# Score products of two head chunks in turn on the two halves of the array's rows, with stacks loaded in halves

## The chip, the cores and the metric

One core of a Trainium2 chip. The metric is the device time of one execution in microseconds, here the median of the runs; a profile of one more execution is read beside it.

## What is computed

A gated cross-attention layer, then a gated mixture-of-experts layer, over 8 batches of 256 tokens with 512 features. Cut to what matters:

```python
# attention: 32 query heads of 16 features, 8 key/value heads, 4 query heads share one
q = layernorm(x) @ Wq.T + bq ; k = ctx @ Wk.T + bk ; v = ctx @ Wv.T + bv
scores = einsum('bgrqd,bgkd->bgrqk', q, k) / sqrt(16)
scores = where(causal_mask, -inf, scores); scores = where(padding_mask, -inf, scores)
out = einsum('bgrqk,bgkd->bgrqd', softmax(scores), v)
x = x + tanh(g_xattn) * (out @ Wo.T + bo)
# experts: the two best of 8 by sigmoid(x @ gate.T) + expert_bias, and a shared expert
x = x + tanh(g_ffn) * moe(layernorm(x))
```

## The kernel before

All engines' streams are written out by hand, with semaphores between them. A first phase does attention, the shared expert and the routing; a second phase (expert_phase, untouched) runs the eight experts.

The first phase works through a batch in 32 units. The 8 key/value heads are four chunks c of two heads. A chunk's queries and keys stand as a stack of 50 rows: high, low and again high parts of 16 features each (so that rounded products add up to full precision), a pad row and a row for the maximum. Chunks with even c stand on partitions 0 to 49, those with odd c on 64 to 113 (`stack`), so the products of a chunk use one half of the array's rows. Unit u takes head g = u // 4 of chunk c = g // 2 and one of four combinations of a query tile and a pair of query heads.

The softmax is made in two passes. `pass1` (TensorE, L897) makes the scores of a unit with queries on partitions, two products of 256 columns into one of two PSUM tiles (ps1); VectorE takes the maximum (L796). After a chunk's eight units the maxima are transposed (item MT), negated (mrow), and a DMA puts them into the stack's row 49 (`max_row`). `pass2` (L915), 14 units later (LAG), makes the scores with keys on partitions, the maximum taken off by row 49, one product of 512 columns into one of two tiles (ps2); ScalarE takes the exponential (L590) into one of eight slots. `pv` (L931) multiplies four units' exponentials with the values, ScalarE copies the result out (`values_out`), `store_a` writes it to DRAM. Behind the last value product of a batch stands a chain: `load_sums` (unit 18 of the next batch), the reciprocal on VectorE (unit 21), `store_r`, `load_r` (unit 22), and the normalising products on VectorE (units 26 and 27).

Between the passes stand items at fixed units: for the next batch T0, T1, K, Q0 to Q3, V0, V1 at units 11 to 22; MT0 to MT2 at 8, 16, 24; for the batch before MT3 at 0 and the output projection W0, W1 at 29, 30; for the one before that X0, X1 at 1, 2, the shared expert H0, H1 at 4, 5, the gate G at 6, D0, D1 at 8, 9. An item is a group of products on TensorE into one of two PSUM tiles (psm), often a copy on ScalarE (the high part) and a subtraction on VectorE (the low part). Each engine works in order. TensorE in a unit: pass 1, items, pass 2, value products, MT. VectorE in a unit: maximum, other steps, items, routing steps. ScalarE in a unit: items, other steps, the exponential. Batches 2 to 6 run in a loop.

Pass 1 of unit u waits for the maximum of unit u-2, pass 2 of unit v for the exponential of v-2, so each has one unit of lead over the engine that empties its tile.

SP issues nearly all DMAs in one queue: `load_stack` for a batch's chunks at units 22 and 30 of the batch before (chunks 0, 1) and 6 and 14 of its own (2, 3), seven DMAs each; `store_q` at units 15, 17, 19, 21 writes the new queries from one of two tiles (q_sg); ScalarE's Q item waits for the store of two items before (L572). Behind the load at unit 14 stand `store_q` of Q0, `store_a`, `max_row`, `store_q` of Q1 and `load_sums`.

Of the kernel before, what the change touches and what calls it, by code (L numbers as in the profile page):

```python
# [14 lines left out]
P = 128  # L15
B = 8
# [56 lines left out]
def attention_phase(nc, y_d, xb_d, sc_d, gates, ident_b, w13, room, early, x, ctxT, bc_mask, bc_maskT, pad_mask, g_xattn, g_ffn, WqT, bq, WkT, bk, WvT, bv, WoT, bo,  # L73
# [3 lines left out]
    with ExitStack() as ctx:  # L77
# [120 lines left out]
        s_stk = [sem(f"s_stk{c}") for c in range(CH)]  # L198
# [91 lines left out]
        def _(sp):  # L290
# [33 lines left out]
            def load_stack(nb, c):  # L324

                ready((s_p2, nb * UNITS - UNITS + 8 * c + 8), (s_qw[c % 2], nb * 32 + 16 * (c // 2) + 16),
                      (s_kw, nb * 16 + 16))
                qs, ks = stack(qst, c), stack(kst, c)
                qv = q_d[nb, c].rearrange("(s d) w q -> w d s q", d=HD)
                kv = k_d[nb, 32 * c:32 * c + 32].rearrange("(s d) w q -> w d s q", d=HD)  # L330
                for row, w in ((0, hi), (HD, lo), (2 * HD, hi)):
                    sp.dma_start(f(qs[row:row + HD]), qv[w]).then_inc(s_stk[c], 16)
                for row, w in ((0, hi), (HD, hi), (2 * HD, lo)):
                    sp.dma_start(f(ks[row:row + HD]), kv[w]).then_inc(s_stk[c], 16)
                sp.dma_start(f(ks[ROW_PAD:ROW_PAD + 1]), pad_d[bass.ds(nb, 1)].unsqueeze(1).broadcast_to([1, 2, L]))\
                  .then_inc(s_stk[c], 16)

            def max_row(b, c, idx):
                ready((s_free, idx[f"MT{c}"] + 1))
                sp.dma_start(f(stack(qst, c)[ROW_MAX:ROW_MAX + 1]), f(mrow[:, c % 2, :])).then_inc(s_max, 16)  # L340

            def store_a(b, c):
                ready((s_aev, b * G + 2 * c + 2))
                sp.dma_start(a_d[b].rearrange("(w j) r (c q) -> (j r) w c q", w=2, c=CH)[:, :, c, :],
                             a_sb[:, c % 2]).then_inc(s_aw[c % 2], 16)

            def load_sums(b):
                for i in range(2):
                    ready((s_aw[i], b * 32 + 32))
                sp.dma_start(den[:, :], a_d[b, :, HD, :]).then_inc(s_den, 16)  # L350
                sp.dma_start(a_dn[:, :, :].rearrange("p c q -> p (c q)"), a_d[b, :, 0:HD, :]).then_inc(s_ar, 16)
# [94 lines left out]
            for s, n in ((s_kw, 16 * B), (s_rw, 16 * B),  # L446
                         (s_qw[0], 32 * B), (s_qw[1], 32 * B), (s_aw[0], 32 * B), (s_aw[1], 32 * B)):
# [4 lines left out]
        def _(pool):  # L452
# [25 lines left out]
            def values(b, c, idx):  # L478

                waits = [(s_pv, b * G - G + 2 * c + 2)]  # L480
# [55 lines left out]
        def _(act):  # L536
# [56 lines left out]
            def values_out(b, g):  # L593
                act.wait_ge(s_pv, b * G + g + 1)
                wait(act, s_aw[(g // 2) % 2], b * 32 + 16 * (g // 4))
# [40 lines left out]
        def _(dve):  # L636
# [88 lines left out]
            def item(name, b, n, par):  # L725
# [19 lines left out]
                elif name[:2] == "MT":  # L745
                    dve.wait_ge(s_item, n + 1)

                    wait(dve, s_max, b * 64 + 16 * (k - 1))
# [93 lines left out]
        def _(pe):  # L842
# [54 lines left out]
            def pass1(b, u, masked):  # L897

                g, w = u // 4, u % 4
                c, t, hp = g // 2, w // 2, w % 2  # L900
                if u % 8 == 0:
                    pe.wait_ge(s_stk[c], (b * 7 + 7) * 16)
                wait(pe, s_mx, b * UNITS + u - 1)
                qs, ks = stack(qst, c), stack(kst, c)
                o = ps1[u % 2]
# [321 lines left out]
```

## Time and profile before

| | us |
|---|---|
| median of 3 runs | 886.9 (884.0 to 895.67) |
| the profiled execution | 889.16 |
| its span, first to last instruction | 887.1 |
| TensorE busy | 754.9 |
| VectorE busy | 463.9 |
| ScalarE busy | 296.1 |
| GpSimd busy | 83.2 |

In the rows PE is TensorE's products, PEld its weight loads, DVE VectorE, ACT ScalarE, POOL GpSimd, SPq the queue of SyncE. A row of the timeline gives start, duration, engine, line, operation, tiles and shapes, the number of instructions merged into it, and in brackets the idle time before it and what ended it. Products are pipelined and their ends modelled, so distances between starts are the better measure. PEclk is the granted clock as a share of 2.4 GHz.

### The profile page before, as it was taken

The numbers are of one execution on the slowest core, as the hardware profiler recorded it, in microseconds if no ns is written. First come the engines' busy times: TensorE is split into PE (matmuls) and PEld (weight loads), VectorE is DVE, ScalarE is ACT, GpSimd is POOL, SyncE is SP. The second block draws the span as 40 slices with busy tenths as digits, with TensorE's granted clock in tenths as the row PEclk, the third lists the DMA queues.
The fourth block names the chain that finished last, engine by engine and source line by source line (L and its number), as shares of the span: only waits on it lengthen the run. The fifth ranks groups of instructions, "written<-read, shape, count | busy, mean of one in ns | idle before, by whom it ended". The sixth has DMA issues, their size and how long they took to land. (4 is left out here: it accounts for less than half of the span.)

```text
span 887.1 us, 15010 instructions
## 1 busy us (share of the span) xinstructions
PE 754.9 (85%) x4513; PEld 499.0 (56%) x4513; DVE 463.9 (52%) x1043; ACT 296.1 (33%) x603; POOL 83.2 (9%) x113
## 2 busy tenths in 40 slices
PE   0559997999699699879969988989917799999998
PEld 0546665667477476657747655756606344444443
DVE  4156655655467466465545746464313355555554
ACT  1113544324244343332334333243301233333332
POOL 6010030201021021010102100010012000000000
PEclk9956969868899797987889897867857799999999
DMA  6972645334534533642353463240145021111111
GB/s 181 273 174 60 141 104 133 96 83 109 89 99 130 108 103 92 136 115 58 99 103 97 105 132 67 59 122 25 60 98 102 30 61 54 54 55 54 51 59 53
DMA packets 65200, 84.86 MB, mean 96 GB/s; under 512 B 15176, under 2 KB 43664, under 8 KB 64912
## 3 DMA queue, kind: packets, MB, share of 16 engines
q1 hardware_dynamic: 61008, 77.58, 35.1%
q0 software_dynamic: 2304, 6.29, 3.8%
q10 hardware_dynamic: 1856, 0.57, 0.3%
q8 instruction: 19, 0.31, 0.1%
q14 instruction: 13, 0.11, 0.0%
HBM read 60.75 MB, written 29.70 MB: 102 GB/s over the span
## 5 line engine op out<-in xcount | busy, mean ns | idle before, releaser
L590 ACT ACTIVATE probs<-ps 128x512 f32<-128x512 f32 x256 | 147.3, 598 | 178.2 <-PE ps L928 176.4
L796 DVE TENSOR_REDUCE mx<-ps 128x2 f32<-128x512 f32 x256 | 172.9, 685 | 38.9 <-PE ps L908 38.5
L908 PE MATMUL ps<-kst,qst 49*128 49x256 f32 x512 | 132.9, 346 | 44.5 <-DVE mx L796 42.2
L908 PEld LDWEIGHTS ps<-kst,qst 49*128 49x128 f32 x512 | 96.5, 215 | 92.4 <-DVE mx L796 60.5
L1075 PE MATMUL ps_h<-w,c_hi 128*128 128x512 bf16 x512 | 133.1, 384 | 5.2 <-PEq L77 5.2
L928 PE MATMUL ps<-qst,kst 50*128 50x512 f32 x256 | 119.7, 488 | 2.0 <-DMA qst<-mrow 1.3
L1126 DVE SCALAR_TENSOR_TENSOR hid<-ps_h,sc_in,up 128x256 bf16<-128x256 f32 x128 | 61.9, 484 | 87.5 <-ACT up L1116 86.5
L1116 ACT ACTIVATE up<-ps_h,sc_in 128x256 f32<-128x256 f32 x128 | 60.7, 474 | 120.5 <-PE ps_h L1075 120.5
L1075 PEld LDWEIGHTS ps_h<-w,c_hi 128*128 128x128 bf16 x512 | 50.0, 99 | 68.0 <-issue 10.7
L941 PE MATMUL psa<-probs,v_st 128*32 128x256 f32 x1024 | 79.1, 432 | 1.2 <-ACT probs L590 1.2
L1093 PE MATMUL ps_o<-probs,hidT 128*128 128x512 bf16 x256 | 76.2, 380 | 0.8 <-DVE hidT L1132 0.8
L928 PEld LDWEIGHTS ps<-qst,kst 50*128 50x128 f32 x256 | 49.5, 203 | 29.9 <-issue 18.2
L848 PE MATMUL psm<-Wo_hi,a_hi 128*128 128x512 f32 x64 | 33.7, 526 | 26.8 <-DVE a_lo L818 25.8
L941 PEld LDWEIGHTS psa<-probs,v_st 128*32 128x32 f32 x1024 | 28.7, 117 | 36.6 <-issue 23.9
L1082 PEld LDWEIGHTS ps_t<-ident_b,hid 128*128 128x128 bf16 x256 | 25.1, 98 | 30.2
L848 PE MATMUL psm<-x_hi,S_hi 128*128 128x256 f32 x128 | 39.7, 310 | 2.0 <-DVE x_lo L758 2.0
L848 PE MATMUL psm<-x_hi,Wq_hi 128*128 128x256 f32 x128 | 40.2, 314 | 1.2 <-DVE x_lo L730 1.2
L738 DVE SCALAR_TENSOR_TENSOR q_sg<-psm,bq_c,q_sg 128x256 fp32r<-128x256 f32 x32 | 15.5, 483 | 47.3 <-ACT q_sg L573 47.3
L813 DVE TENSOR_TENSOR a_dn<-a_dn,a_lo 128x512 f32<-128x512 f32 x16 | 10.9, 687 | 52.2 <-DMA a_lo<-r_d 52.2
L573 ACT ACTIVATE q_sg<-psm,bq_c 128x256 fp32r<-128x256 f32 x32 | 15.1, 473 | 68.3 <-PE psm L848 55.8
L848 PE MATMUL psm<-x_lo,S_hi 128*128 128x256 f32 x128 | 37.9, 296 | 0.0
L848 PE MATMUL psm<-x_hi,S_lo 128*128 128x256 f32 x128 | 37.8, 295 | 0.0
(137 smaller groups left out, 1195.8 us busy)
## 6 DMA issues: line engine op xcount, KB each, us to landing
qst<-q_d SPq DMA_DIRECT2D x96, 128.0 KB
q_d<-q_sg SPq DMA_DIRECT2D x32, 256.0 KB, 2.4
a_d<-a_sb SPq DMA_DIRECT2D x32, 256.0 KB, 2.2
x_in<-in_x SPq DMA_DIRECT2D x8, 512.0 KB, 3.8
c_raw<-in_ctxT SPq DMA_DIRECT2D x8, 512.0 KB, 4.6
w<-in_w13T POOLq DMA_DIRECT2D x8, 512.0 KB, 15.4
x<-in_x SPq DMA_DIRECT2D x8, 512.0 KB, 3.4
a_dn<-a_d SPq DMA_DIRECT2D x8, 512.0 KB
```

The lines of the kernel that those rows point to most:

```text
L590: act.activation(probs[:, v % 8, :], ps2[v % 2][:, :, :].rearrange("p h q -> p (h q)"), ACT.Exp, scale=HD ** -0.5).then_inc(s_exp, 1)
L738: dve.scalar_tensor_tensor(q_sg[:, k % 2, lo, :], m[:, 0:L], bq_c[:, k:k + 1], q_sg[:, k % 2, hi, :].bitcast(F32), ALU.add, ALU.subtract). ...
L796: dve.tensor_reduce(mx[:, c % 2, h:h + 2, w // 2], ps1[u % 2][:, :, :], AX_X, ALU.max)\
L848: last = pe.matmul(outp, a[i][c], w[j][c], start=(c == 0 and i == j), stop=(c == n - 1 and i == lo))
L908: last = pe.matmul(o[:, i, :], qs[0:ROW_MAX, h, t * P:t * P + P], ks[0:ROW_MAX, g % 2, :], start=(i == 0 or not masked), stop=not masked)
L928: pe.matmul(o[:, :, :], ks[0:STACK, g % 2, kc * P:kc * P + P], qs[0:STACK, h:h + 2, :], start=not masked, stop=True).then_inc(s_p2, 1)
L941: last = pe.matmul(o[32 * j:32 * j + 32, 0:L], v_st[:, kc, g, :], probs[:, slot, (j % 2) * L:(j % 2) * L + L], start=(kc == 0), stop=(kc = ...
L1075: last = pe.matmul(o, xb[:, t, c, :], w13[:, e, c, :], start=(c == 0), stop=(c == DC - 1))
L1082: last = pe.transpose(ps_t[k % 2][:, c, :], hid[:, k % 2, c * P:c * P + P], ident_b[:, :])
L1093: last = pe.matmul(ps_o[t][:, :], hidT[:, k % 2, c, :], w2[:, e, c, :], start=(e == 0 and c == 0), stop=(e == E - 1 and c == HC - 1))
L1116: act.activation(up[:, k % 2, :], ps_h[k % 4][:, 0, :], ACT.Silu, scale=sc[:, t, e:e + 1]) .then_inc(s_sl, 1)
L1126: dve.scalar_tensor_tensor(hid[:, k % 2, :], ps_h[k % 4][:, 1, :], sc[:, t, e:e + 1], up[:, k % 2, :], ALU.mult, ALU.mult).then_inc(s_hid, 1)
```

## The change

`pass1` and `pass2` are called in even units only, for a pair of units that is the same combination of two chunks: even c on the lower half of the array's rows, odd c on the upper. Pass 1 makes four products in the order lower, upper, lower, upper, each half into its own PSUM tile; pass 2 one product for each half. A pair waits until both tiles have been read, where a unit waited for its own. VectorE's and ScalarE's order stays; a unit's maximum goes to another place of mx. A group of eight units m now covers one head of each of two chunks, so the stacks are loaded by heads: a load brings half of the columns of both chunks' stacks, in 14 DMAs, and waits for the stores of both. `max_row` and `store_a` issue two DMAs each where they issued one. `values` waits for the value products of the last group that reads the chunk pair, two groups later for even c.

```diff
-            def load_stack(nb, c):
-                ready((s_p2, nb * UNITS - UNITS + 8 * c + 8), (s_qw[c % 2], nb * 32 + 16 * (c // 2) + 16),
-                      (s_kw, nb * 16 + 16))
-                qs, ks = stack(qst, c), stack(kst, c)
-                qv = q_d[nb, c].rearrange("(s d) w q -> w d s q", d=HD)
-                kv = k_d[nb, 32 * c:32 * c + 32].rearrange("(s d) w q -> w d s q", d=HD)
-                for row, w in ((0, hi), (HD, lo), (2 * HD, hi)):
-                    sp.dma_start(f(qs[row:row + HD]), qv[w]).then_inc(s_stk[c], 16)
-                for row, w in ((0, hi), (HD, hi), (2 * HD, lo)):
-                    sp.dma_start(f(ks[row:row + HD]), kv[w]).then_inc(s_stk[c], 16)
-                sp.dma_start(f(ks[ROW_PAD:ROW_PAD + 1]), pad_d[bass.ds(nb, 1)].unsqueeze(1).broadcast_to([1, 2, L]))\
-                  .then_inc(s_stk[c], 16)
+            def load_stack(nb, m):
+                p, gg = m // 2, m % 2
+                ready((s_p2, nb * UNITS - UNITS + 8 * m + 8), (s_qw[0], nb * 32 + 16 * p + 16),
+                      (s_qw[1], nb * 32 + 16 * p + 16), (s_kw, nb * 16 + 16))
+                for side in range(2):
+                    c = 2 * p + side
+                    qs, ks = stack(qst, c), stack(kst, c)
+                    qv = q_d[nb, c].rearrange("(s d) w q -> w d s q", d=HD)
+                    for row, w in ((0, hi), (HD, lo), (2 * HD, hi)):
+                        sp.dma_start(f(qs[row:row + HD, R * gg:R * gg + R]), qv[w][:, R * gg:R * gg + R])\
+                          .then_inc(s_stk[m], 16)
+                    k0 = 32 * c + HD * gg
+                    for row, w in ((0, hi), (HD, hi), (2 * HD, lo)):
+                        sp.dma_start(f(ks[row:row + HD, gg]), k_d[nb, k0:k0 + HD, w]).then_inc(s_stk[m], 16)
+                    sp.dma_start(f(ks[ROW_PAD:ROW_PAD + 1, gg]), pad_d[bass.ds(nb, 1)]).then_inc(s_stk[m], 16)
...
-                waits = [(s_pv, b * G - G + 2 * c + 2)]
+                waits = [(s_pv, b * G - G + 4 * (c // 2) + 4)]
...
-                        g, w = u // 4, u % 4
-                        c = g // 2
+                        m, w, side = u // 8, u // 2 % 4, u % 2
                         dve.wait_ge(s_p1, b * UNITS + u + 1)
-                        h = R * (g % 2) + 2 * (w % 2)
-                        dve.tensor_reduce(mx[:, c % 2, h:h + 2, w // 2], ps1[u % 2][:, :, :], AX_X, ALU.max)\
+                        h = R * side + 2 * (w % 2)
+                        dve.tensor_reduce(mx[:, m % 2, h:h + 2, w // 2], ps1[side][:, :, :], AX_X, ALU.max)\
                             .then_inc(s_mx, 1)
...
             def pass1(b, u, masked):
-                g, w = u // 4, u % 4
-                c, t, hp = g // 2, w // 2, w % 2
+                m, w = u // 8, u // 2 % 4
+                p, gg, t, hp = m // 2, m % 2, w // 2, w % 2
                 if u % 8 == 0:
-                    pe.wait_ge(s_stk[c], (b * 7 + 7) * 16)
-                wait(pe, s_mx, b * UNITS + u - 1)
+                    pe.wait_ge(s_stk[m], (b * 14 + 14) * 16)
+                wait(pe, s_mx, b * UNITS + u)
+                last = [None, None]
                 for i in range(2):
-                    h = R * (g % 2) + 2 * hp + i
-                    last = pe.matmul(o[:, i, :], qs[0:ROW_MAX, h, t * P:t * P + P], ks[0:ROW_MAX, g % 2, :],
-                              start=(i == 0 or not masked), stop=not masked)
+                    for side in range(2):
+                        qs, ks = stack(qst, 2 * p + side), stack(kst, 2 * p + side)
+                        h = R * gg + 2 * hp + i
+                        last[side] = pe.matmul(ps1[side][:, i, :], qs[0:ROW_MAX, h, t * P:t * P + P], ks[0:ROW_MAX, gg, :],
+                                               start=(i == 0 or not masked), stop=not masked)
+                        if i == 1 and not masked:
+                            last[side].then_inc(s_p1, 1)
...
             def pass2(b, v, masked):
...
                 if v % 8 == 0:
-                    pe.wait_ge(s_max, (b * CH + c + 1) * 16)
-                wait(pe, s_exp, b * UNITS + v - 1)
+                    pe.wait_ge(s_max, (b * CH + m + 1) * 32)
+                wait(pe, s_exp, b * UNITS + v)
...
+                for side in range(2):
+                    qs, ks = stack(qst, 2 * p + side), stack(kst, 2 * p + side)
+                    pe.matmul(ps2[side][:, :, :], ks[0:STACK, gg, kc * P:kc * P + P], qs[0:STACK, h:h + 2, :],
+                              start=not masked, stop=True).then_inc(s_p2, 1)
...
-                        if attn:
+                        if attn and u % 2 == 0:
                             pass1(b, u, masked)
...
-                        if attn if v >= 0 else prev:
+                        if v % 2 == 0 and (attn if v >= 0 else prev):
                             pass2(b if v >= 0 else b - 1, v % UNITS, masked)
```

## Rows read from the trace of the kernel before

**Rows 1.** The page's first part: busy us (share of the span) xinstructions.

```profile
PE 754.9 (85%) x4513; PEld 499.0 (56%) x4513; DVE 463.9 (52%) x1043; ACT 296.1 (33%) x603; POOL 83.2 (9%) x113
```

**Rows 2.** Windows, one batch: stretch, us, busy by engine, PEclk, DMA share, GB/s.

```profile
232.65:276.80 44.15, 41.42 (x256) 29.83 (x256) 29.48 (x64) 17.54 (x38) 5.83 (x8) 0.89 0.39 96
276.80:290.80 14.00, 14.00 (x112) 10.66 (x111) 10.15 (x23) 6.58 (x14) 2.53 (x2) 1.00 0.57 135
290.80:304.25 13.45, 8.82 (x73) 5.71 (x72) 4.67 (x11) 3.64 (x7) 0.24 (x1) 0.86 0.72 136
```

**Rows 3.** Timeline of VectorE: start, us, engine line op, tiles, [idle before <-releaser].

```profile
245.89 0.69 DVE L796 TENSOR_REDUCE mx<-ps 128x2 f32<-128x512 f32 x1
...
285.94 0.48 DVE L738 SCALAR_TENSOR_TENSOR q_sg<-psm,bq_c,q_sg 128x256 fp32r<-128x256 f32 x1 [1.05 <-ACT q_sg L573]
286.34 0.68 DVE L796 TENSOR_REDUCE mx<-ps 128x2 f32<-128x512 f32 x1
...
304.25 0.69 DVE L813 TENSOR_TENSOR a_dn<-a_dn,a_lo 128x512 f32<-128x512 f32 x1 [6.39 <-DMA a_lo<-r_d]
```

**Rows 4.** Timeline of SP's queue, the stack load of unit 14 and load_r.

```profile
278.34 1.37 SPq L332 DMA_DIRECT2D qst<-q_d  x3
279.89 1.29 SPq L334 DMA_DIRECT2D kst<-k_d  x3
...
282.25 0.38 SPq L322 DMA_DIRECT2D q_d<-q_sg  x1
...
294.97 0.66 SPq L359 DMA_DIRECT2D a_lo<-r_d  x1
```

**Rows 5.** Timeline of TensorE, two units on one half, from pass 2 to the next item.

```profile
269.64 0.50 PE L928 MATMUL ps<-qst,kst 50*128 50x512 f32 x1
...
270.79 0.66 PE L867 MATMUL psm<-ident,x_n 128*128 128x128 f32 x4
```

**Rows 6.** Timeline of TensorE, the two passes on different halves.

```profile
261.76 0.49 PE L928 MATMUL ps<-qst,kst 50*128 50x512 f32 x1
261.77 0.50 PE L908 MATMUL ps<-kst,qst 49*128 49x256 f32 x2
262.10 0.39 PE L928 MATMUL ps<-qst,kst 50*128 50x512 f32 x1
```

**Rows 7.** Timeline of TensorE: pass 1 of unit 14; Q2's first and last product.

```profile
276.44 0.40 PE L908 MATMUL ps<-kst,qst 49*128 49x256 f32 x2
...
283.62 0.38 PE L848 MATMUL psm<-x_hi,Wq_hi 128*128 128x256 f32 x1
...
285.04 0.28 PE L848 MATMUL psm<-x_hi,Wq_lo 128*128 128x256 f32 x1
```

**Rows 8.** The page's costliest groups: busy us, mean ns | idle before, releaser.

```profile
L590 ACT ACTIVATE probs<-ps 128x512 f32<-128x512 f32 x256 | 147.3, 598 | 178.2 <-PE ps L928 176.4
L796 DVE TENSOR_REDUCE mx<-ps 128x2 f32<-128x512 f32 x256 | 172.9, 685 | 38.9 <-PE ps L908 38.5
```

**Rows 9.** Timeline of TensorE: W1's last product and H0's first.

```profile
243.56 0.39 PE L848 MATMUL psm<-Wo_hi,a_lo 128*128 128x512 f32 x1
...
251.54 0.39 PE L848 MATMUL psm<-x_hi,S_hi 128*128 128x256 f32 x1
```

**Rows 10.** The page's DMA issues: xcount, KB each, us to landing.

```profile
q_d<-q_sg SPq DMA_DIRECT2D x32, 256.0 KB, 2.4
```

**Rows 11.** Timeline of TensorE: the first pass 1 of the kernel.

```profile
56.04 1.22 PE L908 MATMUL ps<-kst,qst 49*128 49x256 f32 x4 [1.36 <-DMA kst<-pad_d]
```

**Rows 12.** Windows around two falls of the granted clock.

```profile
104.84:112.70 7.86, 6.37 (x55) 3.64 (x54) 6.33 (x11) 4.86 (x10) 1.55 (x2) 1.00 0.93 233
112.70:126.36 13.66, 13.66 (x63) 9.26 (x55) 7.99 (x15) 4.87 (x10) 5.09 (x4) 0.50 0.29 69
...
262.89:266.30 3.41, 3.41 (x18) 2.04 (x11) 2.20 (x7) 0.59 (x2) 1.02 (x2) 0.50 0.11 9
```

More of the change, by code:

```diff
@@ L197, in attention_phase @@
         s_qw = [sem(f"s_qw{i}") for i in range(2)]
-        s_stk = [sem(f"s_stk{c}") for c in range(CH)]
+        s_stk = [sem(f"s_stk{m}") for m in range(2 * NT)]
         s_max = sem("s_max")
@@ new lines, in max_row, with store_a @@
+            def max_row(b, m, idx):
+                ready((s_free, idx[f"MT{m}"] + 1))
+                p, gg = m // 2, m % 2
+                for side in range(2):
+                    sp.dma_start(f(stack(qst, 2 * p + side)[ROW_MAX:ROW_MAX + 1, R * gg:R * gg + R]),
+                                 f(mrow[8 * side:8 * side + 8, m % 2, :])).then_inc(s_max, 16)
+            def store_a(b, m):
+                ready((s_aev, b * G + 2 * m + 2))
+                p, gg = m // 2, m % 2
+                for hp in range(2):
+                    sp.dma_start(a_d[b].rearrange("(a h j) r (p s q) -> a h p s (j r) q", a=2, h=2, p=2, s=2)[gg, hp, p],
+                                 a_sb[:, m % 2, hp]).then_inc(s_aw[m % 2], 16)
@@ L746, in item @@
                     dve.wait_ge(s_item, n + 1)
-                    wait(dve, s_max, b * 64 + 16 * (k - 1))
+                    wait(dve, s_max, b * 128 + 32 * (k - 1))
                     dve.tensor_scalar(mrow[:, k % 2, :], m[0:16, 0:P], -1.0, FLOOR, ALU.mult, ALU.min)\
@@ L910, in pass1 @@
                 if masked:
-                    last = pe.matmul(o[:, :, :], ident_b[:, :], mneg[:, t:t + 1, :].broadcast_to([P, 2, L]),
-                                     start=False, stop=True)
-                last.then_inc(s_p1, 1)
+                    for side in range(2):
+                        pe.matmul(ps1[side][:, :, :], ident_b[:, :], mneg[:, t:t + 1, :].broadcast_to([P, 2, L]),
+                                  start=False, stop=True).then_inc(s_p1, 1)
             def pass2(b, v, masked):
-                g, w = v // 4, v % 4
@@ L918, in pass2 @@
[L918 removed]
+                m, w = v // 8, v // 2 % 4
+                p, gg, hp, kc = m // 2, m % 2, w // 2, w % 2
                 if v % 8 == 0:
[L920 to L927 removed]
@@ new lines, in pass2 @@
+                h = R * gg + 2 * hp
+                if masked:
+                    for side in range(2):
+                        pe.matmul(ps2[side][:, :, :], ident_b[:, :], mnegT[:, kc:kc + 1, :].broadcast_to([P, 2, L]),
+                                  start=True, stop=False)
+                for side in range(2):
+                    qs, ks = stack(qst, 2 * p + side), stack(kst, 2 * p + side)
+                    pe.matmul(ps2[side][:, :, :], ks[0:STACK, gg, kc * P:kc * P + P], qs[0:STACK, h:h + 2, :],
+                              start=not masked, stop=True).then_inc(s_p2, 1)
@@ L938, in pv @@
+            def pv(b, n):
+                m, hp = n // 2, n % 2
+                p, gg = m // 2, m % 2
+                pe.wait_ge(s_exp, b * UNITS + 4 * n + 4)
+                if n % 4 == 0:
+                    pe.wait_ge(s_vst, b * CH + 2 * p + 2)
+                wait(pe, s_aev, b * G + n - 1)
+                o = psa[n % 2]
                 for kc in range(NT):
                     for j in range(R):
-                        slot = (4 * g + 2 * (j // 2) + kc) % 8
+                        side = j // 2
+                        g = 2 * (2 * p + side) + gg
+                        slot = (4 * n + 2 * kc + side) % 8
```

29 lines of the change are left out of this document (3 added, 26 removed).

## The prediction

> **What bounds the kernel now.** I read the page's busy shares first [rows 1]: TensorE is busy 85% of the span and no other engine over 52%, which says "TensorE" but not where. So I cut one batch of the steady loop (batches 2 to 6 run there) into three stages with the windows view [rows 2]. Stage A runs from VectorE's first normalising product of unit 26 (232.65) to its K step of unit 13 in the next turn of the loop (276.80): 44.15 us, TensorE busy 41.4. Stage B goes from there to the reciprocal at unit 21 (290.80): 14.00 us, TensorE busy for all of it. Stage C, 13.45 us, has TensorE busy 8.8 only. The reader is to see why in the timelines of VectorE and of SP's queue [rows 3, 4]: the reciprocal feeds store_r and load_r, load_r is issued at 294.97, and VectorE has idled 6.39 us by 304.25, when that transfer has landed. C is a chain of DMAs from the reciprocal on; faster TensorE work inside it ends in the same wait. So what the change is worth is decided in A and B, 58 of 71.6 us.
>
> **What the change gives on TensorE.** Two units with both products on one array half, nothing else between, run from 269.64 to 270.79, 1.15 us [rows 5]: four groups at about 0.24 and some 0.1 at each change of array shape. Where the two passes happen to stand on different halves, the trace already shows the overlap [rows 6]: a pass-2 product and both products of a unit's pass 1 (0.24 + 0.24) start at 261.76 and 261.77, and the next pass-2 product starts 0.34 us later. So a pair after the change costs about 0.24 + 0.24 + 0.1 = 0.58 and saves 0.57 us. Below: nothing, if two halves fed by four weight loads run one after the other; [rows 6] are the nearest and exclude most of that. I take 0.57 on TensorE, 13 pairs per batch outside C: 7.4 us, if nothing waits.
>
> **What it adds: a wait.** Pass 1 of unit u waited for the maximum of unit u-2; a pair now waits for the maxima of both units before it. VectorE's order isn't touched: the maximum of the even unit, then that unit's item, then the maximum of the odd unit. An item needs its products to end, a ScalarE copy, a VectorE subtraction. So the next pair waits for the item of the even unit just before it. Behind that wait on TensorE stand all later items, pass 2 and the value products; ScalarE and VectorE wait for those.
>
> Stage B is four pairs with a Q item in the even unit (14, 16, 18, 20). A Q's twelve products start 1.42 us apart from first to last (Q2, 283.62 and 285.04) [rows 7]. VectorE's subtraction starts 0.90 after that last start, with ScalarE's copy of 0.47 in between, and the next maximum 1.30 after it [rows 3]; a maximum takes 0.69 [rows 8]: with the hand-over 2.04 us until pass 1 may go. A pair is 0.32 (pass 1 and the change of shape) + 1.42 + 2.04 = 3.78 us. Q0 has two routing steps of VectorE in front of the maximum (4.0) and Q1 those and the max-row copy (4.15). What else TensorE has to do after the Q item (pass 2, and in two of the pairs a set of value products) fits into the 2.04. From pass 1 of unit 14 to the reciprocal I get 4.0 + 4.15 + 3.78 + (0.32 + 1.42 + 1.30 + 0.60) = 15.6 us, against 14.36 now (from 276.44 [rows 7] to 290.80). Stage B loses 1.2 us instead of gaining 2.3.
>
> Stage A has nine pairs. Six (28, 4, 6, 8, 10, 12) have a long item in the odd unit or a G, which covers the wait: 6 x 0.57 = 3.4 us gained at most. I take 2.2, since the pair at 12 still waits about 0.85 for the maximum of unit 11 (behind the D1 item, a normalisation and routing steps) and D0 still starts no earlier than its low part is there. The other three (30, 0, 2) carry W1, MT3 and X1 with little behind them. There I walk from the last W1 product, t = 243.56, to the first H0 product, 251.54, 7.98 us now [rows 9]. After: W1's VectorE items let the maximum of 31 start at t + 2.33 (245.89, as now); pass 1 of 0 and 1 at 3.07; maximum 0 at 3.65, max-row copy 4.25, normalisation 4.45, maximum 1 at 4.9; pass 1 of 2 and 3 at 5.6; X1 at 6.0 to 6.7; two ScalarE copies of a 128x512 tile, 0.6 each as the exponential of that shape is [rows 8], to 7.9; subtraction, maximum 3 at 8.55; pass 1 of 4 and 5 at 9.25; H0 at 9.65. That is 1.7 later. Stage A nets -2.2 + 1.7 = -0.5 us.
>
> **What it adds: DMAs on SP's queue.** A stack load becomes 14 issues in place of 7 (56 in place of 28 per batch), the max row and the store of the value sums two in place of one each. The seven of unit 14 take from 278.34 to the next store_q at 282.25, 3.9 us; an issue's price hardly goes with size (three of the key transfers cost what three of the larger query transfers cost) [rows 4]. So 14 take 7.5, with 3.6 us more in front of store_q of Q0. Below: half, if a half-sized one issued in half the time; the nearest rows speak for the full price. Q2's ScalarE copy waits for that store, since q_sg has two buffers. Counted from pass 1 of unit 14: the store issues at 0.25 + 1.54 + 7.5 = 9.3, lands 2.4 later [rows 10] at 11.7; Q2's products would let ScalarE go at 4.0 + 4.15 + 0.32 + 1.42 + 0.4 = 10.3. So Q2 waits 1.4 us, between 0 and 1.5, and with it stage B. The later issues (two stores, two max rows, store_q of Q1, the load of the sums at about 13.8) stay ahead of their users: the sums land about 16, the reciprocal comes at 15.6 + 1.4 = 17.0. Stack loads at units 22, 30 and 6 have 7 us or more before the first use, stage C's chain is issued ahead of its stack load, and the bytes are the same; these cost nothing while the wait for load_r stands, and up to 3.6 us per batch if that cover were gone. In the prologue there is no cover: TensorE waits for the pad row of the first stack now [rows 11], so seven more issues of 0.5 cost 3.6 us once.
>
> **The clock.** In 104.84 to 112.70 the granted clock was 1.00 (2.4 GHz) with TensorE busy 6.37 of 7.86 us; then it was 0.50 (1.2 GHz) for 13.66 us; the shortest such spell is 3.41 us [rows 12]. After the change the stretch from W1 to H0 holds about 6 us of work in 9.65, so a fall before the H items is what the nearest row says; I price it by the shortest spell at half speed, 3.41 / 2 = 1.7 us per batch, in five batches. Ends: 0 and a fall in stage B too (rival 2).
>
> **Sum**, against the profiled execution's own 889.2 (887.1 span and 2.1 outside; 2.3 above the median of the runs): prologue +3.6; stage B (1.2 + 1.4) in seven batches (0 to 6, which prepare a next one) +18.2; stage A -0.5 in five, -2.5; seven pairs of pass 2 in the drain at 0.24, -1.7; clock 5 x 1.7, +8.5. Together +26.1: 915.3, and on the median 886.9 it is **913**.
>
> A rule of the Trainium skill speaks against the change. Its page TensorEngine Tiling (Array Packing), section Performance Considerations (PSUM Bottleneck), says that tiling speeds up the array's work but not the emptying of PSUM, which may then be the limit. The maxima at 0.69 us each agree with that. By that rule alone a pair would be held to its two maxima, 1.4 us, well under the 3.8 above, and the sum would be a gain; it is the order of VectorE's queue, by the rows, that makes a loss.
>
> **Rivals.**
> 1. *The waits cost nothing* (faster). If the odd maximum ran within 0.6 us of the even one everywhere, TensorE's 0.57 would come through: 13 pairs x 0.57 x 7 batches = 52, less 3.6 of the prologue: 886.9 - 48 = 839. For it: TensorE is busy all of stage B. Against it: VectorE is in order, and the item stands between the two maxima. It decides where the item ends before the even unit's pass 1 is read, which no Q, X or W item does.
> 2. *The clock falls in stage B too.* Its work shrinks by 2.3 us of 14.0 while its time grows to 16.6. At 1.2 GHz a Q's products and a pass 1 take twice 1.42 and 0.24, 1.42 + 0.24 = 1.66, of which the chain hides some 0.3: 1.35 us more per pair: 4 x 1.35 x 7 = 38, so 951. Against it: no stage B of the loop shows a fall now. The Trainium skill, TensorE: Matmul & The Clock Gate, section "A second HAM failure mode: psum-queue depth-cycling", tells of a kernel whose short idles between groups of products made the clock go back and forth; no run here shows it yet, since the loop's stage B is at 1.00 [rows 2].
> 3. *The queue hides its issues and the clock holds* (within 2%). Without the 1.4 and the 1.7: +3.6 + 7 x 1.2 - 2.5 - 1.7 = +7.8, 895. For it: issues of 0.4 in place of 0.5 would bring the store of Q0 to its user in time, and all of stage B shows 1.00 now. Against it: a pair of loops through SP and ScalarE that is late by over a microsecond on today's durations.
> 4. *The halves don't overlap* (the change doesn't do what it says). Pass 1 of a pair stays 0.24 longer, on the chain of 13 pairs x 7 batches: 22 more, 935. The overlap in [rows 6] speaks against it.
>
> **Chances.** Forecast 0.38 (its own range 905 to 928), rival 2 0.14, rival 4 0.08, rival 3 0.32, rival 1 0.08. Two per cent is about what a measurement of this kernel can tell from no change: faster 0.08, within 0.32, slower 0.60. The range leaves out rival 1 and the upper part of rival 2, and reaches below rival 3 for a stage A that keeps all its 3.4: 886 to 948.
>
> **What would show it.** Right: TensorE idles before pass 1, released by VectorE's maximum, about 1.7 us after Q2 and Q3 where nothing is idle now; 15 to 17 us from K to the reciprocal; ScalarE's Q2 copy waiting for the store of q_sg; 14 issues of some 0.45 in a row; the first pass 1 at about 59.7; stage C still near 13.5 with its wait on load_r; a granted clock under 1.00 before H0. The two products of a pair must start within 0.1 us of each other, or rival 4 is right. Wrong: stage B under 14 us, or a stage C that grows, which I have not priced.

## The result, and the profile after

The changed kernel takes **955.7 us** (median of ten runs, 948.5 to 962.71) against 887.96 for the kernel before in the same series (881.16 to 895.67): a ratio of 1.0771, with an interval of 1.0729 to 1.0813. It is slower, as forecast, but by 7.7% and not by 3%. The profiled execution takes 959.96, with a span of 957.9. Medians here count every run, while ratios and their intervals leave out runs that were over 1.5% above the fastest of the same kernel.

First the page: its busy shares, which answer to [rows 1], and one of its groups (out<-in xcount | busy, mean ns of one | idle time of the engine before them, and what ended most of it).

```profile
PE 716.9 (75%) x4513; PEld 456.8 (48%) x4513; DVE 459.3 (48%) x1043; ACT 292.5 (31%) x603; POOL 83.5 (9%) x113
...
L916 PE MATMUL ps<-kst,qst 49*128 49x256 f32 x512 | 78.9, 394 | 133.2 <-DVE mx L803 129.9
```

TensorE is busy 38.0 us less than before, so the change did what it says. But TensorE now idles 133.2 us ahead of pass 1, nearly all of it released by VectorE's maximum, and ScalarE idles 65.9 us ahead of the Q copies, released by a store of the queries. The view of all waits (us in total, times, longest) has both; first for the kernel before:

```profile
PE ps L908 <- DVE mx L796: 42.2, 13, 7.0
ACT q_sg L573 <- DMA q_d<-q_sg: 12.5, 2, 12.3
DVE rden L806 <- DMA den<-a_d: 7.4, 1, 7.4
```

and for the changed one:

```profile
PE ps L916 <- DVE mx L803: 129.9, 81, 6.1
ACT q_sg L581 <- DMA q_d<-q_sg: 65.9, 13, 12.7
DVE rden L813 <- DMA den<-a_d: 25.0, 5, 15.5
PE ps L939 <- DMA qst<-mrow: 12.6, 3, 5.9
```

Three of these wait for DMAs: for a store of queries, for the load of the sums, and for a max row. The windows of one loop turn, cut into the stages A, B and C as in [rows 2]:

```profile
259.40:306.20 46.80, 40.72 (x260) 28.12 (x260) 29.58 (x63) 17.54 (x38) 5.84 (x7) 0.82 0.28 79
306.20:327.20 21.00, 13.77 (x120) 10.15 (x117) 9.44 (x23) 6.92 (x15) 2.78 (x3) 1.00 0.39 104
327.20:341.90 14.70, 8.83 (x63) 5.22 (x61) 4.48 (x10) 3.05 (x6) 0.00 (x0) 0.62 0.57 136
```

Stage B is the stage that changed: 21.00 us where it was 14.00, with TensorE busy 13.77 of them. Over the loop's five turns it is 20.2 to 21.0 us. The granted clock is 1.00 in this turn and 0.89 to 0.92 in the other four, of which this is one:

```profile
389.25:409.40 20.15, 15.11 (x119) 10.59 (x115) 8.76 (x22) 6.92 (x15) 2.79 (x3) 0.91 0.38 106
```

TensorE is busy some 1.4 us more at the lower clock, and the stage isn't longer for it: its length is waiting and not a slower TensorE.

The DMA issues show what the waits hang on (xcount, KB each, median us from issue to landing). In the kernel before, the store of the value sums landed in 2.2 us:

```profile
a_d<-a_sb SPq DMA_DIRECT2D x32, 256.0 KB, 2.2
```

In the changed kernel no landing is given for it, and the store of the queries, which the change doesn't touch, lands in 5.1 us where it took 2.4 [rows 10]:

```profile
q_d<-q_sg SPq DMA_DIRECT2D x32, 256.0 KB, 5.1
a_d<-a_sb SPq DMA_DIRECT2D x64, 128.0 KB
```

The timeline of SP's queue in stage B of the changed kernel shows who stands where:

```profile
316.04 0.37 SPq L322 DMA_DIRECT2D q_d<-q_sg  x1
316.72 1.43 SPq L352 DMA_DIRECT2D a_d<-a_sb  x2
318.33 1.43 SPq L345 DMA_DIRECT2D qst<-mrow  x2
320.09 0.38 SPq L322 DMA_DIRECT2D q_d<-q_sg  x1
320.81 0.39 SPq L381 DMA_DIRECT2D sc_d<-sc  x1
324.77 0.72 SPq L358 DMA_DIRECT2D den<-a_d  x1
```

The load of the sums (L358) may go when the two stores of L352 have landed; it goes at 324.77, 6.6 us after the second one was issued (316.72 + 1.43 = 318.15). In the middle of that time, with the stores and two max rows of 4 KB on the way, the window shows the DMA engines 0.13 busy at 34 GB/s:

```profile
318.50:320.50 2.00, 0.81 (x10) 0.59 (x7) 1.27 (x3) 1.08 (x3) 0.00 (x0) 1.00 0.13 34
```

0.13 of 16 engines is about two of them. At 34 GB/s, by an estimate from this window, the 256 KB of the two stores take 7.7 us, and they are on the way for about that long. The store of Q1's queries is issued at 320.09, behind them, and ScalarE's copy of Q3, which needs its tile, shows when it lands (timeline of ScalarE, Q2's copy and Q3's):

```profile
318.13 0.47 ACT L581 ACTIVATE q_sg<-psm,bq_c 128x256 fp32r<-128x256 f32 x1 [4.14 <-DMA q_d<-q_sg]
325.33 0.47 ACT L581 ACTIVATE q_sg<-psm,bq_c 128x256 fp32r<-128x256 f32 x1 [5.75 <-DMA q_d<-q_sg]
```

That is 5.2 us from issue to landing. The last pass 1 of the stage follows from it: the pairs of pass 1 come at 310.04, 315.03, 319.78 and 326.98, and the last step is 7.2 us.

### The profile page after: what moved, and what is told of

Its sections match the earlier page's. It is cut to its first block and busy times, and to the rows that moved or that the text cites. A ratio compares the mean times of both kernels' runs of the same rounds, so it can differ in the third digit from the quotient of the medians.

```text
span 957.9 us, 15456 instructions
## 1 busy us (share of the span) xinstructions
PE 716.9 (75%) x4513; PEld 456.8 (48%) x4513; DVE 459.3 (48%) x1043; ACT 292.5 (31%) x603; POOL 83.5 (9%) x113
## 5 line engine op out<-in xcount | busy, mean ns | idle before, releaser
L916 PE MATMUL ps<-kst,qst 49*128 49x256 f32 x512 | 78.9, 394 | 133.2 <-DVE mx L803 129.9
L916 PEld LDWEIGHTS ps<-kst,qst 49*128 49x128 f32 x512 | 48.4, 233 | 188.5 <-DVE mx L803 156.2
L956 PE MATMUL psa<-probs,v_st 128*32 128x256 f32 x1024 | 90.7, 485 | 1.4 <-ACT probs L598 1.4
L939 PE MATMUL ps<-qst,kst 50*128 50x512 f32 x256 | 72.2, 560 | 13.9 <-DMA qst<-mrow 12.6
L956 PEld LDWEIGHTS psa<-probs,v_st 128*32 128x32 f32 x1024 | 31.2, 128 | 39.4 <-issue 30.6
L581 ACT ACTIVATE q_sg<-psm,bq_c 128x256 fp32r<-128x256 f32 x32 | 15.2, 474 | 111.3 <-DMA q_d<-q_sg 65.9
L492 POOL COPY v_st<-v_tmp 128x64 f32<-128x64 f32 x32 | 8.2, 262 | 457.6 <-PE psa L956 423.2
L939 PEld LDWEIGHTS ps<-qst,kst 50*128 50x128 f32 x256 | 29.5, 227 | 31.2 <-DMA qst<-mrow 13.3
L855 PE MATMUL psm<-x_hi,Wq_lo 128*128 128x256 f32 x128 | 38.7, 302 | 0.0
L855 PE MATMUL psm<-x_lo,Wq_hi 128*128 128x256 f32 x128 | 38.6, 301 | 0.0
```

The source lines that it names most:

```text
L855: last = pe.matmul(outp, a[i][c], w[j][c], start=(c == 0 and i == j), stop=(c == n - 1 and i == lo))
L916: last[side] = pe.matmul(ps1[side][:, i, :], qs[0:ROW_MAX, h, t * P:t * P + P], ks[0:ROW_MAX, gg, :], start=(i == 0 or not masked), stop=n ...
L939: pe.matmul(ps2[side][:, :, :], ks[0:STACK, gg, kc * P:kc * P + P], qs[0:STACK, h:h + 2, :], start=not masked, stop=True).then_inc(s_p2, 1)
L956: last = pe.matmul(o[32 * j:32 * j + 32, 0:L], v_st[:, kc, g, :], probs[:, slot, (j % 2) * L:(j % 2) * L + L], start=(kc == 0), stop=(kc = ...
```

## The experiments

Two theories stood after the comparison. **V**: the order of VectorE's queue; a pair waits behind the item between its two maxima. **S**: the new shape of the store of the value sums, which keeps two DMA engines busy and delays the store of queries, the max row and the load of the sums behind it. The third suspect is the number of issues on SP's queue. The kernels undo or add one of them each, or two where that is said. All ratios are to the kernel before, run on the same chip.

**1. The store cut another way.** The changed kernel with one edit: the two DMAs of `store_a` are cut by the side (64 partitions) and no longer by the head pair, so that the outermost step of each is its 64 rows and not the two sides. Bytes and issues are the same.

```diff
-for hp in range(2):
-    sp.dma_start(a_d[b].rearrange("(a h j) r (p s q) -> a h p s (j r) q", a=2, h=2, p=2, s=2)[gg, hp, p],
-                 a_sb[:, m % 2, hp]).then_inc(s_aw[m % 2], 16)
+for s in range(2):
+    sp.dma_start(a_d[b].rearrange("(a h j) r (p s q) -> a p s (j r) h q", a=2, h=2, p=2, s=2)[gg, p, s],
+                 a_sb[64 * s:64 * s + 64, m % 2]).then_inc(s_aw[m % 2], 16)
```

> The changed kernel with one edit: store_a's two DMAs are cut by side (64 rows of two 1 KB pieces each) in place of by pair of heads (2 groups of 64 rows). Same bytes, same two issues. Theory S (the store spreads over few of the 16 DMA engines, so it and what is queued behind it land late): stage B (K step to reciprocal) falls from 20 to 21 us to about 17, stage C from about 15 to 13.6, and the time from 956 to 915 to 925. Rival Q (it is the number of issues on SP's queue): the number is the same, so the time stays at 950 to 958. Rival V (it is the order of VectorE's queue alone): no change either.

Measured: **913.07** (911.2 to 918.58), ratio 1.0282 [1.0238, 1.0326]. One edit takes back 42.6 us of the 67.7 that were lost. Its DMA issues:

```profile
q_d<-q_sg SPq DMA_DIRECT2D x32, 256.0 KB, 2.1
a_d<-a_sb SPq DMA_DIRECT2D x64, 128.0 KB, 2.6
```

Its waits over the whole span:

```profile
PE ps L916 <- DVE mx L803: 130.6, 74, 10.8
ACT q_sg L581 <- DMA q_d<-q_sg: 25.2, 6, 12.9
DVE rden L813 <- DMA den<-a_d: 6.7, 1, 6.7
```

And the window of stage B of a turn:

```profile
295.20:311.60 16.40, 13.57 (x119) 9.95 (x115) 10.53 (x23) 6.87 (x15) 2.79 (x3) 1.00 0.42 125
```

The store lands in 2.6 us, the store of queries in 2.1 again, the sums wait once (6.7, as before's 7.4), and stage B is 16.4 (16.3 to 17.5 over the loop). S is shown. The wait for the maximum stays what it was (130.6): that is the part that V has to explain.

**2. Both maxima first.** The changed kernel, the store as it was changed; VectorE takes the two maxima of a pair together in the even unit, ahead of that unit's item.

```diff
-if attn:
-    m, w, side = u // 8, u // 2 % 4, u % 2
-    dve.wait_ge(s_p1, b * UNITS + u + 1)
+for side in range(2) if attn and u % 2 == 0 else ():
+    m, w = u // 8, u // 2 % 4
+    dve.wait_ge(s_p1, b * UNITS + u + side + 1)
```

> The changed kernel with one edit: VectorE takes both maxima of a pair before the even unit's other steps and item. Theory V (the pair waits for the even unit's item, since the odd maximum stands behind it): the waits of 0.7 to 2.2 us before pass 1 after Q0, Q1 and X1 go; stage A falls by 2 to 4 us. With theory S true beside it, stage B stays held by the late store and the late load of the sums, near 19 to 20, and the time is 925 to 940. If V is wrong: 950 to 958. If V is all there is: under 905.

Measured: 949.58 (947.18 to 950.77), 1.0679 [1.0648, 1.071], only 6 us less than the changed kernel. Its waits:

```profile
PE ps L916 <- DVE mx L803: 28.5, 31, 2.5
ACT q_sg L581 <- DMA q_d<-q_sg: 82.2, 15, 13.2
```

And the window of stage B of a turn:

```profile
297.70:319.70 22.00, 14.96 (x121) 11.22 (x120) 8.68 (x23) 6.94 (x15) 2.80 (x3) 0.86 0.38 105
```

The wait for the maximum is gone (28.5 us in place of 129.9) and the time is not: the Q copies wait 82.2 for their stores and stage B is 22.0. While the store is slow, it is the store that ends stage B.

**3. Both edits.**

> The changed kernel with both edits: the store cut by side, and both maxima first. S and V together: stage B 14.5 to 16 us (what is left is the longer queue on SP, about 1 to 2 us at Q2), stage C 13.5, stage A 42 to 44, time 875 to 900. If the number of issues on SP's queue is the main cause (Q): above 930.

Measured: 892.69 (892.14 to 895.93), 1.005 [1.0019, 1.0081]. Its waits:

```profile
PE ps L916 <- DVE mx L803: 27.5, 28, 2.4
ACT q_sg L581 <- DMA q_d<-q_sg: 54.6, 16, 12.7
```

So V is worth 20.4 us where the store is wide (913.1 to 892.7) and 6.1 where it isn't (955.7 to 949.6); the store is worth 42.6 without and 56.9 with V's edit. The two waits cover each other in part. In the profiled executions stage B hardly gains by V's edit: it is 16.2 to 17.2 us, against 16.3 to 17.5 in kernel 1. The gain lies in stage A, 12 us over five turns, and ahead of the first normalising product, 9.5 us (157.34 against 166.85). What is left in stage B goes with the 54.6 us of Q copies behind their stores, the queue's part.

**4. Pairs without halves.** The kernel before; TensorE makes two units of one chunk, on one half of the rows, as a pair with a pair's waits.

```diff
-wait(pe, s_mx, b * UNITS + u - 1)
+wait(pe, s_mx, b * UNITS + u - u % 2)
...
-if attn:
-    pass1(b, u, masked)
+for i in range(2) if attn and u % 2 == 0 else ():
+    pass1(b, u + i, masked)
```

> The kernel before with one edit: TensorE runs two neighbouring units of one chunk as a pair (pass 1 of u and u+1, then the items, then pass 2 of v and v+1), and a pair waits for both maxima and both exponentials before it. Stacks, stores and SP's queue are those of before, and both units use the same half of the array. Theory V: the pair's wait alone makes stage B 15.5 to 17 us in place of 14.0 and the time 900 to 920. If the wait costs nothing: 882 to 892.

Measured: 1003.08 (992.18 to 1003.48), 1.1255 [1.1192, 1.1318], far above what either theory gave. The window of stage B of a turn:

```profile
330.70:356.00 25.30, 23.87 (x107) 16.73 (x108) 8.73 (x23) 6.17 (x13) 0.24 (x1) 0.54 0.36 94
```

25.3 us at a granted clock of 0.54, close to the lower level (1.2 GHz), with TensorE busy 23.87 us on the work that took 14.00 at 2.4 GHz [rows 2]. This is the worst of the five turns; in the other four stage B is 19.9 to 20.3 us at 0.76:

```profile
424.57:444.44 19.87, 17.92 (x105) 12.49 (x104) 9.89 (x22) 6.56 (x15) 2.12 (x2) 0.76 0.47 120
```

The changed kernel's stage B has pair waits too and kept 0.89 to 1.00. The mean granted clock of this run is 0.743, of the changed kernel's 0.815. Over the five turns kernel 4 is 73 us longer than the kernel before, and TensorE is busy 77 us more: what the pair wait costs here is paid in slower products and not in idle time.

**5. Pairs without halves, both maxima first.** Kernel 4 with the edit of kernel 2.

> The kernel before with pairs of one chunk on the same half (as in the run of pairs alone), and both maxima first. If VectorE's order is what made the pairs dear (V), the time falls from 1003 to 890 to 920. If it is the work of the pair itself, which the halves don't share here, and the clock that falls with the idle time, it stays above 940.

Measured: 905.11 as the median of four, from 893.37 to 913.91, too scattered for a ratio; the profiled run, 897.39, has a granted clock of 0.851, near the 0.856 of the kernel before. The one edit of VectorE's order takes back some 100 us of kernel 4. That the order counts is shown a second time, without any of the change's DMAs. But here it acts by the clock, which is at 1.00 in stage B of all five turns; what the wait would cost at an unchanged clock, these two kernels don't tell.

**6. Fourteen issues.** The kernel before, each stack load cut into 14 DMAs as in the change, all else as it was.

```diff
-for row, w in ((0, hi), (HD, lo), (2 * HD, hi)):
-    sp.dma_start(f(qs[row:row + HD]), qv[w]).then_inc(s_stk[c], 16)
...
+for gg in range(2):
+    for row, w in ((0, hi), (HD, lo), (2 * HD, hi)):
+        sp.dma_start(f(qs[row:row + HD, R * gg:R * gg + R]), qv[w][:, R * gg:R * gg + R]).then_inc(s_stk[c], 16)
```

> The kernel before with one edit: each stack load is issued as 14 DMAs of half the size in place of 7 (56 in place of 28 per batch); all else as before. Theory Q: the store of Q0 goes out 3.6 us later, ScalarE's Q2 copy waits 2 to 3 us for it (it had 0.6 to spare), stage B is 16 to 17 us, the first pass 1 comes 3 us later, and the time is 903 to 915. If the queue hides the issues: 885 to 893.

Measured: 915.06 (913.35 to 916.04), 1.0369 [1.0282, 1.0457], 26.8 us more than the 888.31 beside it. The windows of stages B and C of a turn:

```profile
292.50:307.20 14.70, 14.70 (x116) 11.28 (x116) 9.66 (x23) 6.56 (x14) 2.04 (x2) 1.00 0.38 111
307.20:322.30 15.10, 8.15 (x67) 5.11 (x67) 4.49 (x10) 3.64 (x7) 0.24 (x1) 0.81 0.60 137
```

And the Q copies' row in its waits:

```profile
ACT q_sg L575 <- DMA q_d<-q_sg: 37.3, 12, 13.1
```

The price of the issues is real, and it is paid elsewhere than I had it. The Q copies wait three times as long as before (37.3), but TensorE has other work there and stage B stays at 14.5 to 14.6 in four of five turns (15.9 in the first). By place the profiled execution (span 914.0 against 887.1) loses 9.5 us up to the first normalising product (162.48 against 153.02), then over the five turns 11.7 in stage A, 3.8 in B and 6.8 in C, and gains 4.9 behind them. Which wait sets each of these the runs don't tell.

**7. The store in two DMAs of 2 x 64 rows, in the kernel before**, meant to show the cost of S by itself.

```diff
-sp.dma_start(a_d[b].rearrange("(w j) r (c q) -> (j r) w c q", w=2, c=CH)[:, :, c, :],
-             a_sb[:, c % 2]).then_inc(s_aw[c % 2], 16)
+for w in range(2):
+    sp.dma_start(a_d[b].rearrange("(w s j) r (c q) -> w c s (j r) q", w=2, s=2, c=CH)[w, c],
+                 a_sb[:, c % 2, w]).then_inc(s_aw[c % 2], 16)
```

> The kernel before with one edit: the store of the value sums is issued as two DMAs of 2 groups of 64 rows, as the changed kernel has it, in place of one of 128 rows. Theory S: it lands 5 to 7 us after its issue in place of 2.2, the store of Q1 behind it lands late too, stage B is 16 to 18 us in place of 14.0, and the time is 900 to 920. If only the second issue counts (0.7 us): 886 to 892.

Measured: 896.86 (886.9 to 900.51), 1.0181 [1.0091, 1.0271]. No slow store: it lands in 1.9 us, and the load of the sums follows the second of them with no wait (DMA issues, then SP's queue):

```profile
a_d<-a_sb SPq DMA_DIRECT2D x64, 128.0 KB, 1.9
...
291.68 0.89 SPq L345 DMA_DIRECT2D a_d<-a_sb  x2
...
295.07 0.72 SPq L351 DMA_DIRECT2D den<-a_d  x1
```

The experiment missed its aim. The likely reason, read off the layout and not tested: in the kernel before, the two groups of 64 rows follow each other in a_d, so that they are one run of 128 rows; in the change the sides stand beside each other in the columns, and can't be one. The run puts the second issue of the store at 1.8% (0.9 to 2.7), though in its profiled execution (886.9) stage B is 14.0 to 14.2 as before. It says nothing of the shape.

**8. Order within pass 1.** Kernel 3 with the products in the order lower, lower, upper, upper.

```diff
-for i in range(2):
-    for side in range(2):
+for side in range(2):
+    for i in range(2):
```

> The kernel with both edits, and pass 1 of a pair in the order lower, lower, upper, upper in place of lower, upper, lower, upper. If only neighbouring products on different halves overlap, a pair's pass 1 takes 0.36 in place of 0.24 us of TensorE, 0.12 x 128 pairs = 15 us at most, of which the waits hide part: 893 to 905. If the overlap doesn't need the alternation: 890 to 895.

Measured: 895.18 (889.43 to 903.42), 1.0112 [1.0062, 1.0162], beside 892.69 and 1.005 [1.0019, 1.0081] for kernel 3 in another series: 2.5 us by the medians, 0.6% by the ratios, whose intervals overlap. In the timelines of both kernels pass 2, where it follows at once and at the full granted clock, starts 0.33 to 0.35 us after the four products of pass 1. No gain from alternating within pass 1 is shown, and the overlap doesn't need it.

**9. SP's order.** Kernel 3; half of the stack load of unit 14 is issued at unit 13, the store of Q0's queries before the other half, that of Q1's ahead of `store_a` and the max row.

> The kernel with both edits (store cut by side, both maxima first), and SP's queue put in another order around the K and Q items: the first half of the last stack load goes out at unit 13 ahead of the store of K, the second half behind the store of Q0, and the store of Q1 ahead of the stores of the sums and the max rows. Same DMAs. Theory Q (what is left over the kernel before is the longer queue in front of the stores of Q0 and Q1): ScalarE's two waits for them in stage B, 6.5 us with some idle time of its own in it, shrink to under 1 us, stage B falls from 16.3 to 14 to 15, stage C by up to 1 us, and the time from 893 to 868 to 882. If the waits only move to the load of the sums: 885 to 893.

Measured: 886.7 (883.49 to 890.87), 0.9971 [0.9936, 1.0006]. Stage B is 15.7 to 16.9, where 14 to 15 was expected. The Q copies' waits are back to 13.7 us in all, and what is late next is the load of the sums, which now stands further back (VectorE's reciprocal):

```profile
296.09 0.55 DVE L817 RECIPROCAL rden<-den 128x64 f32<-128x64 f32 x1 [3.58 <-DMA den<-a_d]
```

**10. A second order.** Kernel 3; half of the load at unit 13, the other half in two parts behind the stores of Q0's and Q1's queries, the last `store_a` at unit 16 in place of 17, the load of the sums ahead of the max row and the scores, the store of Q3's queries at unit 22.

```diff
+if u == 13 and attn:
+    load_stack(b, 3, (0,))
 if u == 14 and nxt:
     store_k(b + 1, idx)
-if u == 14 and attn:
-    load_stack(b, 3)
+if u == 16 and prev:
+    store_a(b - 1, 3)
+if nxt and u in (15, 17, 19):
+    store_q(b + 1, (u - 15) // 2, idx)
+if u in (15, 17) and attn:
+    load_stack(b, 3, (1,), (u == 15, u == 17))
 if u == 18 and prev:
     load_sums(b - 1)
```

> The kernel with both edits (store cut by side, both maxima first) and a second order of SP's queue: half of the last stack load at unit 13, the store of K, the store of Q0, three more of the load, the last store of the sums, the store of Q1, the rest of the load, the load of the sums, and only then the max rows and the scores; the store of Q3 behind load_r. Same DMAs. Theory Q (the place of the load of the sums in the queue is what holds stage B, and the stores bunched around store_r are what hold stage C): stage B falls from 15.8 to 13 to 14, stage C from 15.0 to 13.5, in seven batches, so the time falls from 887 to 855 to 872. If the wait is set elsewhere (the clock, the DMA engines): 880 to 890.

Measured: **878.99** (874.05 to 883.08, twelve runs), 0.9929 [0.9892, 0.9967]. The windows of a turn:

```profile
380.80:427.10 46.30, 42.28 (x260) 29.77 (x261) 28.86 (x63) 17.75 (x38) 5.69 (x7) 0.79 0.28 81
427.10:440.60 13.50, 13.48 (x118) 10.03 (x117) 8.67 (x23) 6.76 (x15) 2.80 (x3) 1.00 0.55 158
440.60:455.50 14.90, 9.30 (x63) 4.72 (x62) 4.72 (x10) 3.04 (x6) 0.00 (x0) 0.64 0.54 133
```

And its waits:

```profile
PE ps L948 <- DMA qst<-mrow: 31.6, 9, 5.6
PE ps L925 <- DVE mx L812: 24.5, 27, 2.3
ACT q_sg L590 <- DMA q_d<-q_sg: 15.0, 3, 12.1
```

Stage B is 13.5 us with TensorE busy for all of it (13.5 to 14.9 over the loop), less than the 14.00 before, as expected. Stage C was expected at 13.5 and is 13.5 to 15.7, still the chain of DMAs. Most of the gain lies in stage A: 231.5 us over the five turns against 241.5 before, where single turns took 44.2 to 52.0. The max rows, which now stand further back in the queue, hold pass 2 back for 31.6 us, the largest of these waits. The time is above the 855 to 872 that theory Q gave. It is the fastest kernel here, 0.7% under the one before, which is less than the 2% that a measurement tells with ease, though the interval leaves out 1.

**11. The same order in the kernel before**, with the load at unit 14 left whole.

> The kernel before, one half per chunk and seven DMAs per stack load, with the same moves on SP's queue (the last store of the sums at unit 16, the load of the sums ahead of the max rows, the store of Q3 behind load_r). Its stage B is held by TensorE, so only stage C can gain: 0 to 1 us in seven batches, 880 to 889. If the queue's order is worth as much here as with the halves: 865 to 875, and then the halves have no part in it.

Measured: 897.32 (884.62 to 898.89), 1.0112 [1.0029, 1.0194]. It is not faster, and above both expectations; what kernel 10 gains is not the order alone.

## Why the prediction was right in its sign and wrong in its size

The sum of the prediction can be set against the profiled executions by place. The cuts are the first normalising products of each batch in VectorE's timeline (before: 153.02, then 533.59, 598.18, 661.07; after: 175.59, 588.42, 663.47, 731.22; kernel 1: 166.85, 563.41, 630.58, 690.04), and the prediction's terms stand where they belong: the prologue and two stages B before the first, five turns of 2.6 - 0.5 + 1.7 between the next two, the drain ahead of the last.

| us more than before | predicted | after | kernel 1 (store cut by side) |
|---|---|---|---|
| up to the first | +8.8 | +22.6 | +13.8 |
| five loop turns | +19.0 | +32.3 | +16.0 |
| the turn of the last batch | 0 | +10.5 | +2.6 |
| drain | -1.7 | +4.9 | -3.4 |
| rest of the span | 0 | +0.6 | +0.4 |
| sum | +26.1 | +70.8 | +29.4 |

Kernel 1 is the kernel that the prediction described: 913.07 where it says 913, and within about 5 us of it at each place. That the changed kernel is 42.6 us above it is one term. But that the sums of kernel 1 agree so closely is luck, as the five loop turns show when they are cut into stages:

| us more than before, five turns | predicted | after | kernel 1 |
|---|---|---|---|
| stage A, with the clock | +6.0 | -7.8 | -4.7 |
| stage B | +13.0 | +32.8 | +14.0 |
| stage C | 0 | +7.3 | +6.7 |

Stage B of kernel 1 is as forecast; in A and C the prediction is wrong by 10.7 and 6.7 us, in opposite ways, so that little of either shows in the sum.

**The step that failed** is "The later issues (two stores, two max rows, ...) stay ahead of their users: the sums land about 16". I counted the new `store_a` as one more issue and gave it, tacitly, the landing of the old one. It moves the same bytes, but its outermost step has two elements (the sides); the pair of stores took 6.6 us from the second issue to the landing, with 0.13 of the DMA engines busy in the middle of it. The Trainium skill has the rule that I should have weighed: its page DMA: Bandwidth & Descriptors, section Rules for kernel authors, says that the number of DMA engines that a transfer uses is set by the slowest dimension of its access patterns and that an outermost dimension of size c under 16 confines it to c engines at most. By that rule the share is, as an estimate, 2 of 16, 0.125; the trace agrees with 0.13, and kernel 1, whose outermost dimension is 64 rows, with a landing of 2.6 us. What is queued behind such a store is late as well: the store of Q1's queries by some 3 us (5.2 to landing), with it Q3's copy, the last pair of the stage and the reciprocal, at 327.19 where the prediction's 17.0 us from pass 1 of unit 14 (305.85) would have been 322.9.

**A stage C that grows** was named as not priced. It is 14.7 to 16.2 us over the loop, against 13.4 to 14.5. It is so in kernel 1 too (14.5 to 16.6), so it is not the slow store. Kernel 6, with the 14 issues alone, has 14.6 to 15.7, and kernel 5, with pairs and both maxima first but none of the change's DMAs, 14.4 to 15.8; the cause stays open.

**The last batch and the first** had no term at all beside the prologue. The last one's +10.5 goes back to 2.6 with the store, the drain's +4.9 to -3.4. In batch 0 the pairs wait behind each other's maxima from the start, and a max row held pass 2 back for 5.05 us. Kernel 6, with the 14 issues alone, is 9.5 us late at the first normalising product.

**Right: the halves overlap.** In the timeline of TensorE, four products of a pair of pass 1, the pair of pass 2, and what comes next:

```profile
335.35 0.51 PE L916 MATMUL ps<-kst,qst 49*128 49x256 f32 x4 [1.06 <-DVE mx L803]
335.69 0.40 PE L939 MATMUL ps<-qst,kst 50*128 50x512 f32 x2
336.02 1.07 PE L956 MATMUL psa<-probs,v_st 128*32 128x256 f32 x16
```

0.34 and 0.33 us, 0.67 for a pair where two units took 1.15 [rows 5] and 0.58 was forecast. Rival 4 is out. Rival 1 is too: the waits do cost.

**Right: the pair waits behind VectorE's item.** The wait of TensorE ahead of the pair that follows Q1 is 2.22 us:

```profile
315.03 0.50 PE L916 MATMUL ps<-kst,qst 49*128 49x256 f32 x4 [2.22 <-DVE mx L803]
```

The first two steps from pair to pair are 4.2 and 5.0 us (305.85, 310.04, 315.03), where 4.0 and 4.15 were worked out. Kernels 2, 3 and 5 show the cause. In kernel 3, where both maxima stand together, the wait is down to 27.5 us in all, so it was the order of the emptying and not its duration. What isn't shown is that this wait and the queue's add up in stage B, as 1.2 and 1.4 do in the prediction: without the wait (kernel 3) stage B is on average still 2.4 us longer than before, with it (kernel 1) 2.8.

**Right: the queue ahead of Q2.** The 14 DMAs of unit 14 go from 309.06 to the store at 316.04, 7.0 us (7.5 forecast), and Q2's copy starts 12.3 us after pass 1 of unit 14 (11.7 forecast). But by kernel 6 this wait costs stage B some half a microsecond in four of five turns as long as TensorE isn't waiting for the pairs as well.

**Right: the walk from W1 to H0. Wrong: the clock there.** W1's last product and H0's first in the timeline of TensorE:

```profile
270.32 0.39 PE L855 MATMUL psm<-Wo_hi,a_lo 128*128 128x512 f32 x1
...
280.51 0.39 PE L855 MATMUL psm<-x_hi,S_hi 128*128 128x256 f32 x1
```

The window ahead of H0 in this turn, and the whole walk in the next:

```profile
276.00:281.00 5.00, 4.85 (x34) 2.61 (x35) 2.96 (x5) 2.65 (x6) 2.52 (x2) 0.66 0.19 45
...
354.04:363.65 9.61, 6.14 (x61) 3.11 (x59) 7.38 (x14) 5.49 (x11) 5.12 (x6) 1.00 0.26 100
```

The walk is 10.19 us in the first of these turns and 9.5 to 9.7 in the loop's other four, where 9.65 was forecast and 7.98 were before [rows 9]. But the granted clock falls ahead of H0 in that one turn only; in the other four it is 1.00 over the whole walk, with TensorE busy 6.1 to 6.2 us of it. So the clock's term, +8.5 in the sum, all but fails to come, which would be most of the error in stage A. The one turn of [rows 2] was also the shortest stage A of five in the kernel before (44.2 to 52.0 us, at a granted clock of 0.74 to 0.89), so falls of the clock were in the baseline already.

**Rival 2** is out as the cause: stage B of the changed kernel has 0.89 to 1.00 and isn't longer in the turns with the lower clock. The fall that it describes came in kernel 4. **Too dear: the prologue.** VectorE's first maximum stands 1.6 us later (58.5 against 56.9) and not 3.6.

**What stays open.** Why the granted clock of stage B falls to 0.54 to 0.76 in kernel 4 and only to 0.89 to 1.00 in the changed kernel, where TensorE idles longer. Which waits take kernel 6's time in stages A and C and in batch 0. What lengthens stage C. What the queue's order is worth without the other two edits, and what the wait for the maxima costs with that order: neither was run.

## What to carry to other kernels

When a change reshapes a transfer, price its landing by the shape that it gets, its outermost dimension first, and not by its bytes and issues; then list what stands behind it in its queue and who waits for that. A faster TensorE can gain nothing where its next pair waits for two tiles that another engine empties with an item in between: pair the emptying too, ahead of the items. Here all three together (store, maxima, queue) turn 7.7% slower into 0.7% faster; the store alone (913.07) or the maxima alone (949.58) leaves another wait in its place. And take the rows of all turns of a loop before one of them is the baseline.

## What was not expected of the hardware

Two stores of 128 KB whose outermost step has two elements took 6.6 us, with a stretch of 2 us in it at 0.13 of the DMA engines and 34 GB/s, against 2.6 us for the same bytes cut by rows, and they doubled the landing of other stores behind them on the queue (2.4 to 5.1 us). And the granted clock of stage B fell to 0.54 in one turn and 0.76 in four when TensorE's products came in pairs on one half in kernel 4, with 1.4 to 2.2 us of the stage idle; in the changed kernel it was 0.89 to 1.00 with 5.0 to 7.2 us idle.
